# A four-layer graph network: joining a two-column table into a wide one inside the first layer's rounds, and staging own rows for groups 4 to 15

**Trace summary.** How to read it: one execution, slowest core, us unless ns; L and a number is a source line. 1 busy time by engine, 2 the same in 40 slices (tenths; PEclk the granted TensorE clock), 3 DMA queues, 4 the chain that set the end, 5 groups by cost and what they waited for, 6 DMA issues and landing times. The chain is left out here.

```text
span 2563.5 us, 48131 instructions
## 1 busy us (share of the span) xinstructions
PE 1877.4 (73%) x9715; PEld 1257.4 (49%) x9715; DVE 2026.7 (79%) x8013; ACT 1723.0 (67%) x4230; POOL 1265.0 (49%) x1261
## 2 busy tenths in 40 slices
PE   3405888888855666568884899666664899999998
PEld 1103555555534555468884444333332455555554
DVE  7706999999959999778886788688886777787775
ACT  4506999999965777689993344799995444444442
POOL 6605666666637666367770000000002577777774
PEclk9857999999986888879996999899997999999999
DMA  6985666666645777656662444599997544445541
GB/s 231 327 6 122 196 196 196 195 194 197 196 130 164 224 216 225 193 151 198 195 198 75 128 129 129 169 304 305 306 304 237 122 104 110 108 106 116 116 112 35
DMA packets 325090, 446.55 MB, mean 174 GB/s; under 512 B 102123, under 2 KB 173786, under 8 KB 324530
## 3 DMA queue, kind: packets, MB, share of 16 engines
q1 hardware_dynamic: 213890, 367.01, 46.8%
q0 software_dynamic: 58304, 74.07, 11.8%
q10 hardware_dynamic: 52736, 3.53, 2.8%
HBM read 289.26 MB, written 185.43 MB: 185 GB/s over the span
## 5 line engine op out<-in xcount | busy, mean ns | idle before, releaser
L2428 POOL DMA_INDIRECT mlp_bx<-t_X,k_bslot x2 | 2.0, 1021 | 598.8 <-POOLq L2712 598.5
L2446 POOL DMA_INDIRECT out_dram<-mlp_ou,mlp_iro x200 | 220.2, 1101 | 85.2 <-issue 73.6
L534 POOL DMA_INDIRECT second_xs<-t_XX,second_irs x200 | 206.1, 1030 | 113.4 <-issue 52.0
L2439 POOL DMA_INDIRECT mlp_xs<-t_X,mlp_irs x200 | 204.3, 1022 | 79.5 <-issue 57.7
L534 POOL DMA_INDIRECT a_xs<-t_XR,a_irs x184 | 188.2, 1023 | 68.0 <-issue 55.1
L534 POOL DMA_INDIRECT o_xs<-t_XX,project_irs x184 | 184.7, 1004 | 67.0 <-issue 55.0
L2487 DVE TENSOR_TENSOR_SCAN mlp_ms<-mlp_fm,mlp_ms,mlp_mm 128x500 f32<-128x500 f32 x98 | 123.2, 1260 | 118.8 <-ACT mlp_mm L2563 111.9
L534 POOL DMA_INDIRECT a_xd<-in_x_dram,a_ird x152 | 153.4, 1009 | 119.5 <-issue 74.9
L2563 ACT ACTIVATE mlp_mm<-mlp_ps_m,mlp_bn 128x500 f32<-128x500 f32 x100 | 67.7, 677 | 185.5 <-PE mlp_ps_m L2623 185.5
L2307 PE MATMUL x_ps_o<-x_ht,x_wd 128*128 128x512 f32 (+1 forms) x198 | 117.4, 677 | 99.9 <-DVE x_ht L2204 83.2
L2610 PE MATMUL mlp_ps_e<-mlp_h,mlp_we 128*128 128x504 f32 x400 | 180.6, 595 | 7.1 <-DMA mlp_b<-in_L_gnn_b_n_dram 5.7
(11 more groups left out here) (417 smaller groups left out, 6369.8 us busy)
## 6 DMA issues: line engine op xcount, KB each, us to landing
first_x<-in_x_dram SPq DMA_DIRECT2D x97, 256.0 KB, 3.6
t_XX<-first_x SPq DMA_DIRECT2D x97, 256.0 KB, 2.6
project_x<-t_XX SPq DMA_DIRECT2D x97, 256.0 KB, 3.4
t_X<-x_x SPq DMA_DIRECT2D x97, 256.0 KB, 4.8
out_dram<-x_ou SPq DMA_DIRECT2D x97, 256.0 KB
t_XR<-in_xr_dram SPq DMA_DIRECT2D x22, 1015.6 KB
t_G<-second_g SPq DMA_DIRECT2D x50, 267.8 KB
t_XX<-first_xo SPq DMA_DIRECT2D x50, 252.0 KB
```

Of the source, the lines that this page charges most:

```text
L534: pool.indirect_dma_start(dst[:, q, lo:hi], None, table, bass.IndirectOffsetOnAxis(ap=idx[:, q:q + 1], axis=0)).then_inc(s_rows, 16)
L2439: pool.indirect_dma_start(Xs[u][:, q, :], None, T["X3"], bass.IndirectOffsetOnAxis(ap=irs[u][:, q:q + 1], axis=0)).then_inc(s_rows[u], 16)
L2446: pool.indirect_dma_start(out, bass.IndirectOffsetOnAxis(ap=iro[s][:, q:q + 1], axis=0), OU[s][:, q, :], None, bounds_check=N - 1, oob_is_ ...
```

**Starting point.**

| what | value |
|---|---|
| time, median of 3 runs | 2571.54 us (2568.76 to 2576.35) |
| time of the profiled execution | 2565.25 us |
| span of its trace | 2563.5 us |
| VectorE (DVE) busy | 2026.7 us, 79% of the span |
| TensorE (PE) busy | 1877.4 us, 73% |
| ScalarE (ACT) busy | 1723.0 us, 67% |
| GpSimd (POOL) busy | 1265.0 us, 49% |
| DMA traffic | 446.55 MB in 325,090 packets, 174 GB/s on average |

**Computes.**

```python
edge_index = jnp.stack([src, dst])
h = jnp.maximum(_layernorm(x, axis=-1), 0.0)
x = x + _L0_gnn_ref(h, edge_index, W, b, prelu_a)     # then three more layers of this form

def _L0_gnn_ref(x, edge_index, W, b, prelu_a):
    loop = jnp.arange(N)
    src = jnp.concatenate([edge_index[0], loop])
    dst = jnp.concatenate([edge_index[1], loop])
    deg = jax.ops.segment_sum(jnp.ones_like(dst), dst, num_segments=N)
    dinv = jnp.where(deg > 0, jax.lax.rsqrt(deg), 0.0)
    norm = dinv[src] * dinv[dst]
    xw = x @ W
    agg = jax.ops.segment_sum(xw[src] * norm[:, None], dst, num_segments=N) + b
    return jnp.where(agg >= 0, agg, prelu_a * agg)
```

**Patch.**

`NR` becomes 16: groups 4 to 15 now fetch `x` and the two columns of `R` apart, with four indirect DMAs each. `XD` holds the own rows of groups 4 to 15, one DMA of SyncE to a group; own rows of all groups from 16 on are gathered by GpSimd. The 25 joins move from ScalarE's queue at the end of the histogram stage to SyncE's queue in the first twelve rounds of the first layer, three in each of the first two rounds and two (at last one) in the others. GpSimd waits for all of them after its gathers of group 15. The store of `R` moves from SyncE's queue to ScalarE's, and SyncE waits for the 25 copies at the end of the histogram stage, where ScalarE waited for them.

```diff
-NR = 4
+NR = 4 + NX
@@ phase_hist, gpsimd
         for j in range(NX):
-            gather_rows(pool, D[j], a["x"], kp.dsti[:, 4 * (j + 1) * GT:(4 * (j + 1) + 1) * GT], s_dg[j])
+            gather_rows(pool, D[j], a["x"], kp.dsti[:, (j + 4) * GT:(j + 5) * GT], s_dg[j])
@@ phase_hist, sync
             keep(j)
-        sp.wait_ge(s_d, 20)
-        sp.dma_start(T["R"][0:MAIN, :].rearrange("(p r) c -> p r c", p=128), RT[:, 0:NF, :]).then_inc(s_st, 16)
-        sp.dma_start(T["R"][MAIN:N, :], RT[0:TAIL, NF, :]).then_inc(s_st, 16)
         sp.wait_ge(s_st, 32)
         sp.wait_ge(s_ds, 16 * NX)
+        sp.wait_ge(kp.s_copied, 16 * PIECES)
@@ phase_hist, scalar
         act.activation(sd[:, :], c1[:, :], ACT.Sqrt).then_inc(s_sd, 1)
-        act.wait_ge(kp.s_copied, 16 * PIECES)
-        act.wait_ge(s_st, 32)
-        for i in range(PIECES):
-            act.dma_start(piece(T["XR"], i)[:, 128:XR], piece(T["R"], i)).then_inc(kp.s_joined, 16)
+        act.wait_ge(s_d, 20)
+        act.dma_start(T["R"][0:MAIN, :].rearrange("(p r) c -> p r c", p=128), RT[:, 0:NF, :]).then_inc(s_st, 16)
+        act.dma_start(T["R"][MAIN:N, :], RT[0:TAIL, NF, :]).then_inc(s_st, 16)
@@ phase_first
     def gathers(t):
-        own, table = t < 4 or t % 4 > 0, t < NR
-        return 1 + own + table
+        return 3 if t < 4 else 2
...
-    e_s1, s_own = m.ring("e_x1_stored", 2), sem("own_loaded")
+    e_s1, s_own = m.ring("e_x1_stored", 2), m.ring("own_loaded", 4)
...
-        if u:
-            return landed(t, u, 4, 2 * GT) + 16 * GT * (NR // 4)
-        return landed(t, 0, 4, GT) + 16 * GT * (NR // 4 + 1)
+        return landed(t, u, 4, 2 * GT) + 16 * GT
@@ phase_first, sync: load(t, u)
-            if u == 0 and there(t, NGE) and not before(t, 4):
+            if before(t, NR) and not before(t, 4):
                 gate(kp, sp, e_x1, t - 3)
-                sp.dma_start(Xd[0][:, :, :], T["XD"].rearrange("(p k) d -> p k d", p=RW)[:, bass.ds(t - 4, GT), :]).then_inc(s_own, 16)
+                sp.dma_start(Xd[u][:, :, :], slot_rows(T["XD"], t - 4)).then_inc(s_own[u], 16)
@@ phase_first, sync: body(t, u)
             load(t + 1, (u + 1) % 4)
+            if before(t, 12):
+                lo = 3 * t if t < 2 else 2 * t + 2
+                for i in range(lo, min(lo + (3 if t < 2 else 2), PIECES)):
+                    sp.dma_start(piece(T["XR"], i)[:, D:XR], piece(T["R"], i)).then_inc(kp.s_joined, 16)
@@ phase_first, gpsimd
-            if u and not before(t, 4):
+            if not before(t, NR):
                 gate(kp, pool, e_x1, t - 3)
                 gather_rows(pool, Xd[u], a["x"], ird[u], s_rows[u])
@@ phase_first, vector: stats(t, u)
-            if u == 0 and not before(t, 4):
-                dve.wait_ge(s_own, landed(t - 4, 0, 4))
+            if before(t, NR) and not before(t, 4):
+                dve.wait_ge(s_own[u], landed(t - 4, u, 4))
```

**Estimate beforehand.** The prediction took the joins at the seam, where nothing computes, as time on the path, and the rounds as 10.6 us with ScalarE full. Its terms, -68 + 10 + 4 = -54 us, gave 2517 us, range 2500 to 2545.

**Effect.** Change in run time: -1.8%.

The changed kernel took 2525.98 us (median of 4, 2523.78 to 2528.59) against 2572.18 us before (median of 4): ratio 0.982, 95% interval 0.9802 to 0.9838, some 46 us less. The spans of the two profiled executions differ by less, 2563.5 - 2525.4 = 38.1 us: the one of before (2565.25 us) was quicker than all timed runs of before, the one of after (2527.12 us) lies among its own.

A forecast was written before the change was run, and what follows sets the result against it.

The forecast's parts named there:

- The seam: Between histogram stage and first layer: moving the joins away lets the layer start near 127 us, removing about 68 us.
- GpSimd's eighth gather: In each group from 4 on, GpSimd issues eight gathers instead of seven on average, 10.6 us a round; charged 4 us.
- The joins in the rounds: In twelve first-layer rounds: 11.8 us of DMA per 10.6 us round, about 14 us too much, some hidden; charged 10 us.
- way to the other side: First layer: joins hold up loads behind them for 58 us, gathers add 24 us, giving 2585 us; slower had chance 0.04.

**Why the prediction came out in its range, with one term far off.**

The cause of the gain: the 25 joins, the DMAs that write the two columns of `R` into `XR`, ran alone between the histogram stage and the first layer (67.94 us in which no engine computed). They now run under the first layer's rounds, and its first round starts 67.9 us earlier. The cause of what was given back: two joins a round hold up the queue that issues them and the stores beside them, whichever queue that is. In the changed kernel eight rounds, from round 4's start to round 12's, grew from 10.7 to 14.1 us each, VectorE waiting for their dense loads, 28 us in all; with one join a round, and the rest at the seam, they took 10.7 us.

- **The seam.** Forecast: 68 us off the path, the layer starting near 127 us. Measured: round 0 comes 67.9 us earlier, with the first load at 130.69 us instead of 195.62 us, 64.9 us earlier; the other 2.9 us came between that load and round 0's reciprocal and were not forecast. With the joins alone put back at the seam the time was that of before (ratio 0.9997), so this move is all that the change gains by.
- **GpSimd's eighth gather.** Forecast: 8 x 1.33 = 10.6 us a round, just the round; 4 us were charged for it and 24 us feared. Measured: nothing. GpSimd issued for 332.5 us of a 340 us stretch, and the rounds there stayed at 10.7 us. It fits, with hardly any room left.
- **The joins in the rounds: the step that failed.** Forecast: 7.0 us of other packets and 4.8 us of joins a round, 14 us too much over twelve rounds, part of it hidden by loads issued ahead: 10 us. Measured: 28 us, nearly three times the charge. Loads issued ahead did hide it up to round 4's start, and then each of eight rounds lost 3.4 us. The error was to price only the overflow beyond a DMA that is never idle. With one join a round and the rest at the seam, the eight rounds kept 86 us while the DMA share rose from 0.65 to 0.85, so by the shares a join takes 0.20 x 86 / 8 = 2.2 us of the engines, and two a round would need (0.65 + 0.40) x 86 = 90 us in 86: hardly an overflow. But shares can't strictly be added (one run has 1.07), and the engines were not kept full there: they were 0.73 busy in a stretch of 114 us that holds the eight rounds of the changed kernel. SyncE issues in program order: the store stands behind the joins, it landed a median 7.7 us after its issue where it took 2.6 us before, the next load waits for that store, and the load reaches VectorE late. The forecast had this chain, joins holding up the loads behind them, only as its way to the other side, at 58 us; it cost half of that.
- **How much is room in the DMA engines and how much is order in the queue** is settled only in part. From round 0's start to round 12's the changed kernel took 151.7 to 154.3 us in three traces, against 127.0 us before and 127.2 us with one join a round. With two joins a round issued behind the stores it was 148.5 and 149.2 us, with all on ScalarE's queue 145.9 us, with one on each of the two queues 142.9 us. So some 16 us or more stayed wherever two joins a round were issued, and up to 11 us hung on the queue. What stayed is not the same wait each time: on ScalarE's queue VectorE hardly waited for loads, but ScalarE, full before, was held up to 4.82 us in an issue in the eight rounds; and with one join on each queue the rounds slowed only from round 6 on and then took 13.4 us. The issue of a join took 0.48 us when the queue was clear, and a store behind it was held for up to 6.13 us; what in the queue holds it was not tried, and that the engines lack room is argued and not shown.
- **The clock** of TensorE, granted at 0.86 on average in one slow round, is no cause: the round ahead of it had taken 14.52 us at 1.00, the upper level. It fell after the rounds had slowed.

That the sixteen DMA engines are shared whatever the queue shows in the stores: with all joins on ScalarE's queue and none on SyncE's, SyncE's stores still landed a median 8.2 us after their issue, against 2.6 us before. The Trainium skill states the same: in "DMA: Bandwidth & Descriptors", section "Issuing engines are not separate DMA queues", DMAs of several engines "ultimately run on the same 16 DMA engines and interleave", and issuing from more engines saves only the issuing time, which it calls "usually small relative to the DMA itself". The trace agrees for the larger part: with the joins on ScalarE's queue, or one on each of the two, the eight rounds still took 12.2 and 12.7 us each. But the issuing time was not small here, 4.26 us for two joins and 3.65 us for the store behind them.

The sum by the traces: -67.9 + 28.2 + 0 = -39.7 us, where -54 us was forecast from -68 + 10 + 4. The medians fell by 46 us, since the profiled execution of before was some 7 us under its median. That 2526 us lies nearer to the forecast 2517 us than the terms do is luck: no trace shows where those 7 us lie. The fall is 1.8%; the forecast gave "faster" 0.92 and "same" 0.04, while its own range reached up to 2545 us, a fall of 1.0%, so with a line drawn at 2% these chances were too sure.

**What to carry to other kernels.**

Work of DMA queues moved from an idle seam under a busy loop isn't paid by its overflow over the engines' busy share: look at how much the issuing queue waits for computation in one round (5.5 us here) and how much the share has left, and try the smallest dose first. Here one piece a round was free and the second cost 3.4 us a round, so more rounds with one piece each would be the thing to reach for (not tried; more groups would then have to fetch the two tables apart).

**What the runs showed of the hardware.**

- A join of 2,000 rows of 8 bytes, 15.6 KB, took 67.94 / 25 = 2.7 us in the trace of before, with nothing else to do; 82.74 / 25 = 3.3 us with the joins put back at the seam, on a chip where before took 2581.93 us; and 33.41 / 13 = 2.6 us with thirteen of them there, on a chip where before took 2572.93 us.
- Chips differ for one kernel and not alike for two: from that last chip to a third one the time of before rose from 2572.93 to 2580.24 us, and that of the changed kernel fell from 2527.51 to 2523.86 us.
- A DMA's issue can be held by what was issued before it: the store of 256 KB took 0.34 us to issue before, 1.47 to 2.25 us behind one join a round, 3.65 us behind two, and up to 6.13 us behind one join while another ran on ScalarE's queue.
- The DMA share can pass 1: 1.07 with joins on a second queue, while the rounds were still 12.2 us. So it counts some time more than once, and 1 is no ceiling to sum against.
- At the seam the DMA engines were 0.86 busy and moved 6 GB/s in 8-byte rows. The Trainium skill, "DMA: Bandwidth & Descriptors", section "Specifications", gives 512 B as the least transfer for full rate; the trace agrees, as 8-byte rows are far from the 195 GB/s of the rounds.
